# Attention half: values in groups of four with their row sums, exponentials by head, VectorE's work by unit

### What does this kernel compute?

```python
xn = layernorm(x)                                  # x: 8 x 512 x 256, float32
q, k, v = xn @ Wq, xn @ Wk, xn @ Wv                # 16 query heads, 4 key/value heads, 64 wide
q, k = rope(q), rope(k)
attn = q @ k.T / sqrt(64) + slopes[h] * (key_pos - query_pos)
attn = softmax(attn, axis=-1)
x + (attn @ v) @ Wo + mixture_of_depths_ffn(xn)    # the ffn half is phase one, which is not changed
```

### Which lines change?

TensorE no longer issues the weighted values one to four units at a time in between: it issues units 4 to 7 of a group, and their row sums, in unit 0 of the next group, and units 0 to 3 with theirs in unit 4. Scores and exponentials are released by head (`j`) instead of by unit. The transposed maxima go through `bank_o` instead of `bank_d`, and behind the maxima product of unit 5. VectorE's normalization moves from unit 7 to the next unit 0, its rotation sums mostly to unit 0, its rotation products to units 4 (and 0 or 5), and some work of ScalarE and GpSimd in group 2 moves by one or two units.

```diff
@@ ScalarE
-                    act.activation(p[:, kt], bank_s[:], ACT.Exp).then_inc(exp_done, 1)
+                    for j in range(2):
+                        act.wait_ge(score_mm, 2 * n + j + 1)
+                        act.activation(p[:, kt, j], bank_s[:, j], ACT.Exp).then_inc(exp_done, 1)
...
@@ VectorE
-                    if u == 5 and not (is_last(b) and g == KV - 1):
-                        negate(s + 1)
                     if (m := max_unit(b, g, u)):
                         maxima(*m)
+                    if u == 5 and not (is_last(b) and g == KV - 1):
+                        negate(s + 1)
                     if g % 2 == 1 and u < 3:
                         add_part(g, u + 1)
-                    n = u - (1 if g == 2 else 0)
-                    if n in (0, 1) and rotates(b, g):
-                        sum_queries(s + 2, n)
+                    if u == 0 and (past(b, 1) or g > 0):
+                        normalize(2 * s - 2, 0)
+                    if u == 0 and rotates(b, g) and g != 2:
+                        for n in range(2):
+                            sum_queries(s + 2, n)
                     if u in (0, 2) and g == 2 and not is_last(b):
                         sum_keys(b + 1, u // 2)
+                    if u == 0 and g == 2 and projects(b, 1):
+                        for n in range(2):
+                            turn_queries(s + 2, b + 1, 0, n)
+                    if u == 3 and (past(b, 1) or g > 0):
+                        normalize(2 * s - 1, 1)
                     if u in (3, 4) and g == 1 and not is_last(b):
                         turn_keys(b + 1, u - 3)
-                    if u == 3 and (past(b, 1) or g > 0):
-                        normalize(2 * s - 1, 1)
-                    n = u - (5 if g == 1 else 4)
-                    if n in (0, 1) and projects(b, g):
-                        turn_queries(s + 3, b + (g + 3) // KV, (g + 3) % KV, n)
+                    if u in (3, 4) and g == 2 and rotates(b, g):
+                        sum_queries(s + 2, u - 3)
+                    if u == 4 and g in (0, 3) and projects(b, g):
+                        for n in range(2):
+                            turn_queries(s + 3, b + (g + 3) // KV, (g + 3) % KV, n)
+                    if u in (4, 5) and g == 2 and projects(b, g):
+                        turn_queries(s + 3, b + 1, 1, u - 4)
                     if u == 7 and g % 2 == 0:
                         add_part(g, 0)
-                    if u == 7:
-                        normalize(2 * s, 0)
@@ TensorE
         def transpose_maxima(f, parity):
             pe.wait_ge(max_done, UNITS * (f + 1))
-            if past(f, 2):
-                pe.wait_ge(o_done, 2 * (f - 1))
             if past(f, 1):
+                pe.wait_ge(raw_done, 2 * f - 1)
                 pe.wait_ge(neg_lo, f)
-            pe.transpose(bank_d[:, 0:P], mx[:, parity], ident[:]).then_inc(maxT_mm, 1)
+            pe.transpose(bank_o[:, 0:P], mx[:, parity], ident[:]).then_inc(maxT_mm, 1)
@@ scores
-            if past(b, 1) or g > 0 or u > 0:
-                pe.wait_ge(exp_done, UNITS * s + u)
...
             for j in range(2):
+                if past(b, 1) or g > 0 or u > 0:
+                    pe.wait_ge(exp_done, 2 * (UNITS * s + u) + j - 1)
...
-            last.then_inc(score_mm, 1)
+                last.then_inc(score_mm, 1)
@@ TensorE, body
                     scores(b, g, u)
+                    if (m := max_unit(b, g, u)):
+                        maxima(*m)
                     if u == 5 and not (is_last(b) and g == KV - 1):
                         transpose_maxima(s + 1, (g + 1) % 2)
-                    if (m := max_unit(b, g, u)):
-                        maxima(*m)
...
-                    n = u - (4 if g == 1 else 2)
+                    n = u - (6 if g == 1 else 2)
                     if n in (0, 1) and projects(b, g):
                         queries_part(g, n)
...
-                    if holds_values(b, g, u):
-                        continue
-                    if u == odd_sums(g) and g % 2 == 0 and (past(b, 1) or g > 0):
-                        row_sums(2 * s - 1, None)
-                    if u == even_sums(g) and g % 2 == 1:
-                        row_sums(2 * s, s + 1 if nxt or g < KV - 1 else None)
-                    upto = UNITS * g + u - (0 if (g, u) == (1, 3) and nxt else 1)
-                    for n in range(done, upto + 1):
-                        if n >= 0:
-                            weighted_values(b, n // UNITS, n % UNITS)
...
+                    if u == 0 and (past(b, 1) or g > 0):
+                        for n in range(TT, UNITS):
+                            weighted_values(b if g else b - 1, (g - 1) % KV, n)
+                        row_sums(2 * s - 1)
+                    if u == TT:
+                        for n in range(TT):
+                            weighted_values(b, g, n)
+                        row_sums(2 * s)
```

More of the change, by code:

```diff
@@ L660, in rotates @@
         return not (is_last(b) and g >= 2)
[L662 to L678, removed]
     CONSTANTS = 16 * 2
@@ L714, in place_q1 @@
             if past(f, 4):
-                sp.wait_ge(score_mm, UNITS * (f - 3))
+                sp.wait_ge(score_mm, 2 * UNITS * (f - 3))
             for j in range(2):
@@ L748, in place_q2 @@
             if past(f, 2):
-                sp.wait_ge(score_mm, UNITS * (f - 1))
+                sp.wait_ge(score_mm, 2 * UNITS * (f - 1))
             heads = q2[:, slot].rearrange("p (n j) l -> p n j l", j=2)
@@ L850, in add_weights @@
             if kt == 1:
-                pool.wait_ge(exp_done, n + 1)
+                pool.wait_ge(exp_done, 2 * (n + 1))
                 if past(r, 1):
@@ L872, in body @@
                     add_weights(s, u)
-                    if u == 2 and rotates(b, g):
+                    if u == (4 if g == 2 else 2) and rotates(b, g):
                         lo_queries(s + 2, g % 2, 0)
@@ L878, in body @@
                         lo_keys(b + 1, 0)
-                    if u == 4 and rotates(b, g):
+                    if u == (5 if g == 2 else 4) and rotates(b, g):
                         lo_queries(s + 2, g % 2, 1)
@@ L954, in body @@
                     n, kt, r = UNITS * s + u, u % TT, 2 * s + u // TT
-                    act.wait_ge(score_mm, n + 1)
                     if past(b, 1) or n >= TT:
@@ L965, in body @@
                         keys_hi(b + 1, 0)
-                    if u == (2 if g == 2 else 1) and rotates(b, g):
+                    if u == (3 if g == 2 else 1) and rotates(b, g):
                         queries_hi(s + 2, b + (g + 2) // KV, (g + 2) % KV, 0)
@@ L969, in body @@
                         invert(2 * s - 1)
-                    if u == (3 if g == 2 else 2) and (past(b, 1) or g > 0):
+                    if u == 2 and (past(b, 1) or g > 0):
                         output_hi(2 * s - 2, 0, (2 * g - 2) % OT, *before)
-                    if u == 3 and rotates(b, g):
+                    if u == (4 if g == 2 else 3) and rotates(b, g):
                         queries_hi(s + 2, b + (g + 2) // KV, (g + 2) % KV, 1)
@@ L1048, in negate @@
                 dve.wait_ge(max_in, MAX_IN * f)
-            dve.tensor_scalar(nmh[:], bank_d[:, 0:P], -1.0, None, ALU.mult).then_inc(neg_hi, 1)
+            dve.tensor_scalar(nmh[:], bank_o[:, 0:P], -1.0, None, ALU.mult).then_inc(neg_hi, 1)
             dve.wait_ge(neg_hi, f + 1)
-            dve.scalar_tensor_tensor(out=nml[:], in0=bank_d[:, 0:P], scalar=-1.0, in1=nmh[:].bitcast(F32),
+            dve.scalar_tensor_tensor(out=nml[:], in0=bank_o[:, 0:P], scalar=-1.0, in1=nmh[:].bitcast(F32),
                                      op0=ALU.mult, op1=ALU.subtract).then_inc(neg_lo, 1)
@@ L1112, in body @@
                 for u in range(UNITS):
+                    if (m := max_unit(b, g, u)):
+                        maxima(*m)
                     if u == 5 and not (is_last(b) and g == KV - 1):
                         negate(s + 1)
-                    if (m := max_unit(b, g, u)):
-                        maxima(*m)
                     if g % 2 == 1 and u < 3:
                         add_part(g, u + 1)
-                    n = u - (1 if g == 2 else 0)
-                    if n in (0, 1) and rotates(b, g):
-                        sum_queries(s + 2, n)
+                    if u == 0 and (past(b, 1) or g > 0):
[3 more added lines that the diff above has]
+                            sum_queries(s + 2, n)
                     if u in (0, 2) and g == 2 and not is_last(b):
                         sum_keys(b + 1, u // 2)
+                    if u == 0 and g == 2 and projects(b, 1):
[3 more added lines that the diff above has]
+                        normalize(2 * s - 1, 1)
                     if u in (3, 4) and g == 1 and not is_last(b):
                         turn_keys(b + 1, u - 3)
-                    if u == 3 and (past(b, 1) or g > 0):
-                        normalize(2 * s - 1, 1)
-                    n = u - (5 if g == 1 else 4)
```

(45 more changed lines are left out.)

### What does the profiler show before the change?

The page is one execution under the profiler, slowest core; times in us unless marked ns, Lnnn a source line. Parts: engine busy times, 40 slices in busy tenths (PEclk is TensorE's granted clock), DMA queues, the critical chain, the costliest instruction groups (busy, mean ns, idle before and its releaser), DMA issues.

```text
span 1172.6 us, 17877 instructions
## 1 busy us (share of the span) xinstructions
PE 1088.3 (93%) x5456; PEld 719.1 (61%) x5456; DVE 849.1 (72%) x1255; ACT 552.8 (47%) x811; POOL 740.2 (63%) x404
## 2 busy tenths in 40 slices
PE   3978996689999999999999999999999999999997
PEld 2978996445465646574656565656565666566454
DVE  7989894667867776778777876776777677867632
ACT  4634552225445444545454545454545454545553
POOL 4355451236767576768675868585858585858674
PEclk9989999679999999999999999999999999999998
DMA  5522312754435543554365436453545364535400
GB/s 193 180 109 72 120 61 73 153 139 104 105 86 138 118 112 87 136 117 113 86 144 117 113 82 147 108 122 83 142 104 126 81 150 102 127 70 127 108 11 18
DMA packets 86427, 128.37 MB, mean 109 GB/s; under 512 B 27498, under 2 KB 45420, under 8 KB 85872
## 3 DMA queue, kind: packets, MB, share of 16 engines
q1 hardware_dynamic: 86384, 127.85, 44.6%
HBM read 22.43 MB, written 16.78 MB: 33 GB/s over the span
## 4 chain that ended last, share of the span: by engine, by line
PE 73%; DVE 5%; issue 2%; SPq 1%; DMA 1%; POOL 1%; ACT 0%; DVEq 0%; POOLq 0%; ACTq 0%
PE a_bank_o L1265 20%; PE a_bank_s L1251 12%; PE a_bank_m L1226 10%; PE a_bank_s L1252 9%; PE a_bank_f L1162 7%; PE a_bank_f L1191 7%; PE a_bank_d L1276 5%; PE a_bank_f L1179 2%; DVE a_straight L1019 2%; DVE a_mx L1042 2%; DVE a_ks L1034 1%; DMA a_swapped<-a_qs 1%; POOL a_psum L858 0%; DVE a_q L998 0%; PE a_bank_m L1201 0%
## 5 line engine op out<-in xcount | busy, mean ns | idle before, releaser
L1042 DVE TENSOR_REDUCE a_mx<-a_bank_m 128x2 f32<-128x1024 f32 x251 | 306.3, 1220 | 214.6 <-PE a_bank_m L1226 213.6
L961 ACT ACTIVATE a_p<-a_bank_s 128x1024 f32<-128x1024 f32 x256 | 262.6, 1026 | 357.7 <-PE a_bank_s L1252 342.7
L858 POOL TENSOR_TENSOR a_psum<-a_psum,a_p 128x1024 f32<-128x1024 f32 x128 | 309.2, 2415 | 23.3 <-ACT a_p L961 17.6
L854 POOL TENSOR_TENSOR a_psum<-a_p 128x1024 f32<-128x1024 f32 x64 | 157.3, 2457 | 248.9 <-PE a_bank_d L1276 130.6
L1265 PE MATMUL a_bank_o<-a_p,a_v 128*64 128x512 f32 x1024 | 252.1, 608 | 0.1
L1251 PE MATMUL a_bank_s<-a_q,a_k 68*128 68x512 f32 x512 | 219.1, 428 | 3.5 <-DVE a_mx L1042 1.6
L1252 PE MATMUL a_bank_s<-a_q,a_k 128*128 128x512 f32 x512 | 203.8, 398 | 0.0
L1226 PE MATMUL a_bank_m<-a_k,a_q 66*128 66x512 f32 x502 | 166.4, 413 | 22.6 <-DVE a_mx L1042 15.6
L1251 PEld LDWEIGHTS a_bank_s<-a_q,a_k 68*128 68x128 f32 x512 | 96.8, 189 | 135.3 <-issue 85.4
L1265 PEld LDWEIGHTS a_bank_o<-a_p,a_v 128*64 128x64 f32 x1024 | 63.7, 137 | 121.1 <-issue 118.0
L1226 PEld LDWEIGHTS a_bank_m<-a_k,a_q 66*128 66x128 f32 x502 | 90.8, 192 | 55.7 <-DVE a_mx L1042 28.6
(11 more groups left out here) (158 smaller groups left out, 1682.8 us busy)
## 6 DMA issues: line engine op xcount, KB each, us to landing
a_q<-a_qs SPq DMA_DIRECT2D x128, 256.0 KB, 4.3
a_swapped<-a_qs SPq DMA_DIRECT2D x128, 128.0 KB, 2.3
a_q<-a_qs SPq DMA_DIRECT2D x128, 128.0 KB, 2.3
a_k<-a_ks SPq DMA_DIRECT2D x96, 128.0 KB, 3.9
kept_xT<-scratch_xt SPq DMA_DIRECT2D x8, 1024.0 KB, 5.0
x<-in_x SPq DMA_DIRECT2D x8, 512.0 KB, 4.0
scratch_xt<-xTh SPq DMA_DIRECT2D x8, 512.0 KB, 4.4
scratch_xt<-xTl SPq DMA_DIRECT2D x8, 512.0 KB, 5.1
```

Source lines behind the costliest of these rows:

```text
L854: pool.tensor_tensor(psum[:], p[:, 0], p[:, 1], ALU.add).then_inc(psum_done, 1)
L858: pool.tensor_tensor(psum[:], psum[:], p[:, kt], ALU.add).then_inc(psum_done, 1)
L961: act.activation(p[:, kt], bank_s[:], ACT.Exp).then_inc(exp_done, 1)
L1042: dve.tensor_reduce(mx[:, parity, 2 * i:2 * i + 2], bank[:], axis=AX.X, op=ALU.max).then_inc(max_done, 1)
```

### What were the times without the change?

| what | value |
|---|---|
| median of 3 runs | 1174.99 us |
| the profiled execution: its own time, its span | 1174.46 us, 1172.6 us |
| busy: TensorE, VectorE, GpSimd, ScalarE | 1088.3, 849.1, 740.2, 552.8 us |
| TensorE busy between 518 and 636 us, about a batch | 116.35 of 118.00 us |
| mean granted clock in that stretch | 1.00 |
| share of TensorE in the chain that ended last | 73% |

### What happened to the run time?

Slower: a run takes 1.1% more time than it did.

The changed kernel took 1188.67 us (median of 4 runs, 1185.49 to 1192.36), against 1175.17 us (1174.78 to 1176.23) for the kernel before on the same chip: a ratio of 1.0112, 95% interval 1.0084 to 1.0139. It is 1.1% slower: under the 2% from which a change counts as slower here, but clear of the scatter, and outside the range that was given. The profiled execution took 1185.5 us, with a span of 1183.7 us against 1172.6 before, so its trace accounts for 11.1 us of the difference. The two slower runs of the changed kernel, near 1192 us, left no trace.

What follows compares the result with a forecast made beforehand. TensorE was taken to bound the attention half, busy 116.35 of 118.00 us. 1175 - 24.7 (runs) - 8 (waits) + 13 (light units) = 1155 us, with looser coupling to ScalarE 1152 us, range 1133 to 1169.

Steps and rivals of the forecast that it cites:

- A run of float32 products costs 0.34 us: TensorE's attention stream: 0.34 us to enter and leave each run; 17 runs a batch become 8, saving 24.7 us.
- About 1 us a batch less waiting for VectorE: TensorE's waits for VectorE's maxima, about 5 us a batch at most, shrink by about 1 us: 8 us.
- Light units cost 1.65 us a batch: Six units a batch with only scores and maxima: 0.4 us for three, some 0.15 for three that also transpose; 13 us.
- The rival: VectorE's packed unit 0 and GpSimd's bunched sums come late, 1.5 us at each of 64 groups; say 1190 us, slower 0.12.
- The sum was made for a batch with projections, times eight: Whole attention half: savings and costs counted per batch and taken over 8 batches, 1175 - 24.7 - 8 + 13 = 1155 us.
- ScalarE has room for exponentials by head: ScalarE's exponentials: twice some 0.6 us by head for 1.03 us before, which ScalarE has room for.

### Why was the prediction wrong?

The forecast was 1152 us, faster by 2%; the kernel became slower by 1.1%. **The main cause is that TensorE, which works through one list in order, came to wait at nine places of every full batch, eight of them before a product of the row maxima: 5.3 us against 1.8 us before, which took back more than the 2.7 us a batch that the grouping saved. Two late pieces of work in group 2 were enough to decide the sign:** with the keys of the next batch copied ahead of the queries and VectorE's second rotation product put behind the reduction of unit 6, and nothing else changed, the kernel took 1173.4 us, 0.4% less than the kernel before on the same chip, and a batch 115.0 us instead of 116.6.

Light units are those with only scores and maxima, three of the six in a batch with a transposition besides; a border is the entering and leaving of a run of float32 products. Point by point:

- *A run of float32 products costs 0.34 us, nine fewer a batch save 3.06 us, 24.7 us in all.* The mechanism was right and the size nearly so. Without its waits a batch fell from 114.0 to 111.3 us, 2.7 us or 0.30 us a run; and one run cut in two made its unit 0.35 us longer (5.94 to 6.29 us).
- *About 1 us a batch less waiting for VectorE.* The one wait that the batch before had, 1.8 us in unit 4 of group 2, did go. By the starts of the products no more than that held the stream, though the old trace listed 25 us for some five batches, 16.9 us of it waits of weight loads. But the step took them as something only to be taken from, and asked of no other reduction what the new order puts ahead of it.
- *Light units cost 1.65 us a batch.* They cost 2.84 us. The loop was rightly seen, but a turn of it takes 2.05 us against 1.5 us of work, so that three waits are 0.50 to 0.54 us and not 0.4, and the other three were priced at 0.15 us, as if the transposition filled the gap. It takes some 0.14 us of TensorE's stream (0.03 us until the next product starts, and 0.11 us that this product then takes longer), so that two of these waits are 0.39 us; the third, in group 2, is 0.51 us, with the reduction itself late behind a late transposition. With the reduction cut to 0.69 us by leaving out half of the keys, all six waits went, 0.3 us of one came back as a wait for ScalarE, and the kernel took 1163.1 us.
- *Nothing was entered for group 2's units 5 to 7.* This is the step that failed. The change moves VectorE's rotation sums of this group from units 1 and 2 to 3 and 4, and with them ScalarE's copies to 3 and 4 and GpSimd's differences to 4 and 5; the rotation products and the order of the copies stay where they were. The prediction checked unit 0, where the most VectorE work was packed, and there the wait is 0.15 us in group 2 and none in the others but for the light units'. In unit 5 of group 2 the maxima need keys whose copy stands behind the delayed queries (1.1 us), and in unit 7 a reduction stands behind a rotation product that waits 1.1 us for GpSimd (1.2 us). Moving only the key copy gave nothing (1189.3 us): unit 7's wait grew from 1.2 to 1.9 us.
- *The rival: VectorE's packed unit 0 and GpSimd's bunched sums, 1190 us.* Its time was near by luck, and its mechanism was half right: it had row sums late before every group of values, where GpSimd is late in group 2 only, and acts through VectorE's list, while the row sums were never held for more than 0.15 us in a full batch.
- *The sum was made for a batch with projections, times eight.* The last one has few, so most of its units are light and it grew by 4.8 us, 116.3 to 121.1 us with the end. That also was missing. With the reduction over half of the keys it took 116.4 us, though 1.6 us of that gain is a stretch at half the clock that the changed kernel had and this run had not.
- *ScalarE has room for exponentials by head.* Right on the whole: a pair takes 1.09 us for 1.03, and a single exponential over both heads, with the scores released by unit, made the kernel 1218.1 us. Between 400 and 1000 us no product of TensorE waited for an exponential; in the last batch six did, 2.9 us in all.

Put right, the full batch is: -2.7 us of borders, -1.8 us for the old wait, +2.8 us behind light units, +2.4 us in group 2, so +0.7 us, which is what it measured; and the last batch another 4.8 us. Both moves and the half reduction together gave 1148.2 us, near what the forecast had counted on. Of the 11.1 us between the profiled executions, 4.2 us lie ahead of the first score product, in a part whose length scatters by more than that; the two runs near 1192 us have no trace, and what made them 6 us longer stays open. What the move of the transposition to another bank did by itself was not tried either.

### What carries over to other kernels?

When an in-order engine is 99% busy and small fillers are gathered into large ones, the saving is real and can be read from the borders, but the fillers had a second job: they covered a hand-over loop. List the units that are left bare, and compare their work (here 1.5 us) with the round trip of every single-buffered tile in them (here 2.05 us).

For work that moves to a later slot, follow each engine's list down to the next thing that the bounding engine needs: one operation that waits for a late partner holds all that stands behind it. Put what the bounding engine waits for ahead of what may wait itself, and count the first and last rounds apart.

### What did the runs show of the hardware?

VectorE's busy time fell by 41.5 us with the same 1255 instructions. One operation, the sum of the two rotated halves, fell by more than that, from 96.5 to 42.7 us; others grew, the same sum for the keys by 4.6 us. The group before and in the changed kernel:

```profile
L1019 DVE TENSOR_TENSOR a_straight<-a_straight,a_swapped 128x512 f32<-128x512 f32 x64 | 96.5, 1510 | 7.1 <-DMA a_swapped<-a_qs 7.1
...
L1002 DVE TENSOR_TENSOR a_straight<-a_straight,a_swapped 128x512 f32<-128x512 f32 x64 | 42.7, 700 | 7.0 <-DMA a_swapped<-a_qs 7.0
```

Its two inputs are both in SBUF. Before, 29 of the 64 took 2.0 to 2.85 us, and every one of these ran beside an operation of GpSimd; the 27 without one took 0.68 us, but so did 8 that had one beside them. Now most of them run in unit 0, where GpSimd waits for exponentials, and take 684 ns in the median. In its table of specifications (section Specifications), the Trainium skill's page "GPSIMD Engine Reference" says that GpSimd shares its SBUF interfaces with VectorE, with contention for VectorE instructions that have two SBUF inputs. The trace before agrees, in that all the slow ones had GpSimd at work beside them; that 8 others, and in the changed kernel 14 at 0.68 to 0.91 us, ran beside it almost unharmed stays open. The two that share the work with a bank of TensorE's results (L993, L997) took 681 to 687 ns on average. That VectorE was relieved by 5% of its work brought the kernel nothing, as its place in the order held TensorE, not its load.

The second thing is the float32 transposition of the maxima, 128x128, listed with 0.27 us: the next product starts 0.03 us after it and then takes 0.34 us, where 0.23 us is usual, to the start of its successor, 0.14 us in all. An operation's listed time isn't what it takes of TensorE's stream; the distance between starts is.
